# Row casts half a block earlier, x loaded in two steps around the first gathers, and part of the own products ahead of block 0

## What was changed

In block b, at slot 10, ACT now casts the rows of block b + 4; before, it cast those of block b + 3 at slot 0 of block b. DVE counts a row at slot 9 and makes its start at slot 10 (before: 8 and 9). SP loads all first row buffers (three of the four were issued by ACT before), x's first piece between them, and the other two pieces only when block 0's gathers have landed. Four of the 13 own groups and the first search for x's largest value run ahead of block 0; the other nine stand in its slots 1 to 9. The splits of x are moved: ACT's to slots 11, 13, 15 (from 13, 14, 15), DVE's first to 16 (from 15). No arithmetic is added or dropped.

```diff
...
 LAST_SLOTS = -(-LAST_P // SW)
 SEG = N // NB
 X_PIECES = ((0, 8), (8, 16), (16, NB))
-LARGEST_AT = (0, 2, 4)
+LARGEST_AT = (None, 2, 4)
 TOP_AT, SCALES_AT, SPREAD_AT = 5, 8, 12
-HIGH_AT, LOW_AT = (13, 14, 15), (15, 18, 20)
+HIGH_AT, LOW_AT = (11, 13, 15), (16, 18, 20)
 OWN = [(h, min(4, HS - h)) for h in range(0, HS, 4)]
+OWN_FIRST = 4
 EARLY_MOST = 48
 CHUNK_ENDS = (1, 3, 7, 11, 15, 19, 22, 24, NB)
 CHUNKS = list(zip((0,) + CHUNK_ENDS, CHUNK_ENDS))
...
             step(i)
 
 
-def load_inputs(sp, t, x, S):
+def load_inputs(sp, t, x, S, pieces):
     full = x[0:(NB - 1) * BN, :].rearrange("(b p t) f -> p b (t f)", p=P, t=2)
-    for k, (a, z) in enumerate(X_PIECES):
+    for k in pieces:
+        a, z = X_PIECES[k]
         if z == NB:
             sp.wait_ge(S["x_cleared"], 1)
         out = t["x"][:, 2 * a * F:2 * z * F].rearrange("p (b q) -> p b q", q=2 * F)
...
 
         @block.sync
         def _(sp):
-            load_rows(sp, 0)
-            load_inputs(sp, {"x": xf}, x, S)
+            for b in range(2):
+                load_rows(sp, b)
+            load_inputs(sp, {"x": xf}, x, S, range(1))
+            for b in range(2, ROW_RING):
+                load_rows(sp, b)
+            sp.wait_ge(win_in[0], 32)
+            load_inputs(sp, {"x": xf}, x, S, range(1, len(X_PIECES)))
 
             def start_values(b):
                 sp.wait_ge(S["starts_known"], b + 1)
...
                 start_of(b)
                 find_below(b + 2)
                 pick_rows(b + 2)
+            ready_own_weights()
             dve.wait_ge(S["consts"], CONSTS)
             dv.memset(total[:, :], 0.0)
             step(dv.tensor_copy(ebase[:, :], ebase_i[:, :]))
             for b in range(2, 4):
                 count_row(b)
                 start_of(b)
-            ready_own_weights()
+            largest(0)
             make_keys(0)
             for b in range(NB + 2):
                 u = b - 2
...
                         offset(u)
                     if s == 7 and 0 <= u < NB:
                         sums(u)
-                    if s == 8 and 1 <= b < NB - 3:
+                    if s == 9 and 1 <= b < NB - 3:
                         count_row(b + 3)
-                    if s == 9 and 1 <= b < NB - 3:
+                    if s == 10 and 1 <= b < NB - 3:
                         start_of(b + 3)
                     if s == 12 and 0 <= u < NB:
                         normalise(u)
...
 
             for b in range(4):
                 find_rows(b)
+            for m in range(OWN_FIRST):
+                turn_x(m)
+                if m >= 1:
+                    own_product(m - 1)
             turn_keys(0)
-            turn_x(0)
+            own_product(OWN_FIRST - 1)
             pe.wait_ge(S["starts_known"], 4)
             for b in range(NB + 2):
                 u = b - 2
...
                             pe.wait_ge(S["few_ready"], 2)
                             nc.tensor.matmul(few_ps[:, 1, 0:4], ones[0:1, :], few[0:1, :].bitcast(F32),
                                              start=True, stop=True).then_inc(S["few_out"], 1)
-                        if s < len(OWN):
-                            own_product(s)
-                        if s + 1 < len(OWN):
-                            turn_x(s + 1)
+                        if OWN_FIRST <= OWN_FIRST + s - 1 < len(OWN):
+                            own_product(OWN_FIRST + s - 1)
+                        if OWN_FIRST + s < len(OWN):
+                            turn_x(OWN_FIRST + s)
                     if s == 1 and 0 <= u < NB:
                         messages(u)
                     if s == 3 and 1 <= b < NB - 3:
...
                 a.activation(rows[b % 2][:, 0:HR + 1], (rows_i[b % ROW_RING] if b < LATE else late_rows_i)[:, :],
                              ACT.Identity, bias=shift[:, b:b + 1]).then_inc(S["rows_float"], 1)
 
-            for b in range(1, 4):
-                load_rows(act, b)
             act.wait_ge(S["eps_ready"], 1)
             a.activation(std[:, 0:1], eps[:, :], ACT.Sqrt)
             act.wait_ge(S["rows_ready"], 1)
...
             load_weights(act, {"wi": wi, "wj": wj, "we": we, "bi": bi, "bj": bje, "be": be_t[:, :]}, W0, b0, We, be, S)
             for b in range(2, 4):
                 float_rows(b)
-            x_turned(0)
+            for m in range(OWN_FIRST):
+                x_turned(m)
+                if m >= 1:
+                    own_out(m - 1)
             tables(0)
+            own_out(OWN_FIRST - 1)
             root_degrees(0)
             for b in range(NB + 2):
                 u = b - 2
...
                             early_sums(u)
                     if b < NB and s < slots(b):
                         pair_out(b, s)
-                    if b == 0 and s < len(OWN):
-                        own_out(s)
-                    if b == 0 and s + 1 < len(OWN):
-                        x_turned(s + 1)
-                    if s == 0 and 1 <= b < NB - 3:
-                        float_rows(b + 3)
+                    if b == 0 and OWN_FIRST <= OWN_FIRST + s - 1 < len(OWN):
+                        own_out(OWN_FIRST + s - 1)
+                    if b == 0 and OWN_FIRST + s < len(OWN):
+                        x_turned(OWN_FIRST + s)
+                    if s == 10 and b + 4 < NB:
+                        float_rows(b + 4)
                     if SL * b + s in HIGH_AT:
                         act.wait_ge(S["scale_ready"], 1)
                         split_high(HIGH_AT.index(SL * b + s))
```

## What the kernel has to compute

```python
# layer 0
h = x @ W + b_W;  xi, xj = jnp.split(h, 2, axis=-1)
xji = xj[src] + (edge_attr_128 @ W_e + b_We)
deg = segment_sum(ones(E), dst)
x1 = layernorm(x + xi + segment_sum(xji / (deg[dst][:, None] + 1e-6), dst))
# layer 1, with a self loop for each node
dinv = rsqrt(deg + 1)
out = segment_sum((x1 @ W1)[src] * (dinv[src] * dinv[dst])[:, None], dst) + b
y = leaky_relu(batch_norm(out) * gamma + beta)
result = layernorm(x1 + y)
```

## Where the time went without the edit

| quantity | value |
|---|---|
| median of 3 runs | 1037.52 us (1036.76 to 1038.27) |
| profiled execution, its own time | 1040.23 us |
| span of that profile | 1038.4 us |
| PE busy | 911.3 us (88%) |
| DVE busy | 705.9 us (68%) |
| ACT busy | 460.5 us (44%) |
| chain that ended last | PE 68%, DVE 17%, ACT 6%, issue 5% |
| granted clock of PE, mean | 0.975 of full speed |

### One profiled run, no edit

The page is one execution under the profiler, slowest core; times in us unless marked ns, Lnnn a source line. Parts: engine busy times, 40 slices in busy tenths (PEclk is TensorE's granted clock), DMA queues, the critical chain, the costliest instruction groups (busy, mean ns, idle before and its releaser), DMA issues.

```text
span 1038.4 us, 30938 instructions
## 1 busy us (share of the span) xinstructions
PE 911.3 (88%) x12235; PEld 798.3 (77%) x12235; DVE 705.9 (68%) x1638; ACT 460.5 (44%) x983; POOL 304.9 (29%) x401
## 2 busy tenths in 40 slices
PE   3857888888988888988889988899999999999995
PEld 2746777767877777877778877788998888888874
DVE  5877888887798888798777897779884211112245
ACT  2754545555545555545455445555554200000026
POOL 2112444223344324244222443233443101111200
PEclk9969889999899999999999999999999999999998
DMA  5308977876778666757557664766766797778835
GB/s 163 98 27 305 335 283 245 279 263 250 252 246 280 209 220 252 262 191 261 185 199 248 200 235 133 263 233 213 240 242 211 281 388 307 269 285 306 303 97 169
DMA packets 96765, 244.76 MB, mean 236 GB/s; under 512 B 42632, under 2 KB 64838, under 8 KB 90726
## 3 DMA queue, kind: packets, MB, share of 16 engines
q1 hardware_dynamic: 93718, 238.84, 66.0%
q0 software_dynamic: 1600, 3.28, 0.9%
q10 hardware_dynamic: 1296, 0.59, 0.3%
HBM read 183.82 MB, written 58.85 MB: 234 GB/s over the span
## 4 chain that ended last, share of the span: by engine, by line
PE 68%; DVE 17%; ACT 6%; issue 5%; DMA 1%; another core or an unknown queue 1%; ACTq 0%; POOL 0%; DVEq 0%
PE x_ps L860 19%; PE pair_ps L935 17%; PE pair_ps L842 11%; PE e_ps L879 10%; PE x_ps L868 8%; DVE key_oh L604 4%; DVE streams L624 3%; DVE lo_oh L601 2%; ACT counts L1041 2%; DVE zown L709 1%; PE pair_ps L944 1%; PE j_ps L965 1%; PE u_vps L1387 1%; DMA gsrc<-in_src,start_i 1%; DMA counts_kept<-counts 1%
## 5 line engine op out<-in xcount | busy, mean ns | idle before, releaser
L1041 ACT CAST counts<-pair_ps 128x784 bf16<-128x784 f32 x391 | 317.0, 816 | 319.4 <-PE pair_ps L842 309.9
L860 PE MATMUL x_ps<-counts,xsplit 128*128 128x256 bf16 (+1 forms) x2450 | 313.8, 275 | 2.1 <-issue 2.1
L601 DVE TENSOR_TENSOR lo_oh<-counter,lo_t 128x1024 bf16<-128x1024 bf16 x391 | 273.1, 698 | 36.5 <-PE pair_ps L842 31.5
L842 PE MATMUL pair_ps<-key_oh,lo_oh 128*128 128x100 bf16 x3128 | 210.8, 210 | 92.3 <-DVE key_oh L604 83.3
L842 PEld LDWEIGHTS pair_ps<-key_oh,lo_oh 128*128 128x128 bf16 x3128 | 179.5, 99 | 123.8 <-DVE key_oh L604 100.8
L860 PEld LDWEIGHTS x_ps<-counts,xsplit 128*128 128x128 f16 x2450 | 224.8, 99 | 33.8 <-issue 9.6
L604 DVE TENSOR_TENSOR key_oh<-counter,key_t 128x800 bf16<-128x800 bf16 x391 | 234.0, 598 | 0.0
L879 PE MATMUL e_ps<-streams 128*32 128x128 f32 x3528 | 108.7, 277 | 0.3 <-issue 0.3
L462 POOL TENSOR_SCALAR quot<-deg 128x2 f32<-128x2 f32 x25 | 5.7, 226 | 350.6 <-DVE junk L581 339.2
L868 PE MATMUL x_ps<-counts,zown 128*128 128x256 bf16 (+1 forms) x840 | 105.8, 269 | 0.0
L879 PEld LDWEIGHTS e_ps<-streams 128*32 128x32 f32 x3528 | 95.0, 111 | 5.2 <-issue 1.0
(11 more groups left out here) (179 smaller groups left out, 878.9 us busy)
## 6 DMA issues: line engine op xcount, KB each, us to landing
streams<-in_edge_attr SPq DMA_DIRECT2D x196, 576.0 KB
counts_kept<-counts SPq DMA_DIRECT2D x10, 1600.0 KB
streams<-counts_kept SPq DMA_DIRECT2D x6, 1600.0 KB, 6.6
counts<-counts_kept SPq DMA_DIRECT2D x4, 1600.0 KB, 6.6
counts_kept<-counts SPq DMA_DIRECT2D x2, 3136.0 KB
streams<-counts_kept SPq DMA_DIRECT2D x2, 3136.0 KB, 14.5
edst<-in_dst SPq DMA_DIRECT2D x196, 4.5 KB
streams<-in_x SPq DMA_DIRECT2D x3, 1024.0 KB, 6.3
```

Of the source, the lines that this page charges most:

```text
L601: dv.tensor_tensor(lo_oh[:, at % RING, :, :, :], counter[:, :, :].unsqueeze(1).to_broadcast([P, SW // 2, P, 2]), pairs(lo_t[b % 2][:, w]). ...
L842: last = nc.tensor.matmul(pair_ps[at % 2][:, half_of, col:col + KW], lo_oh[:, at % RING, w // 2, :, w % 2], key_oh[:, at % RING, w // 2, : ...
L860: last = nc.tensor.matmul(x_ps[:, 0, 0:n], xsplit[:, q // 2, q % 2, :], by_hi[:, q // 2, :], start=(q == 0), stop=(q == 2 * HS - 1))
L1041: a.copy(out.rearrange("p h (g n) -> p h g n", g=2), pair_ps[at % 2][:, :, 0:4 * KW].rearrange("p g (n h) -> p h g n", h=HI)[:, 0:HS]).the ...
```

## Timing with the edit

The changed kernel takes 943.30 us as a median of 4 runs (941.87 to 944.12), against 1037.89 us (1036.76 to 1038.48) of the kernel before. The profiled execution took 944.12 us.

A forecast was written before the change was run, and what follows sets the result against it. PE and DVE were taken to share the pace of a block from about block 3 on. From 1037.5 us, 62 for the blocks and 2 for the start came off, giving 973 us, range 956 to 994.

The forecast's parts named there:

- DVE's stall causes PE's gaps: At block starts: DVE loses 4.08 us before `find_below`, then PE runs dry for 1.85 and 1.40 us.
- What PE gets back in the blocks: From about block 3 on: PE's 66.2 us wait for one-hots mostly goes, about 62 us with the blocks outside.
- 6 us as a remainder: Over 19 blocks: 0.3 us a block of PE's one-hot wait stays, leaving 60 us of 66.2 gained.
- 2 us for the blocks outside: Blocks outside the profiled stretch: their gain raises 60 us to about 62.
- The start, put at 2 us net: Start of the kernel: 4 us gained from own groups, less some 2 us of ACT standing, net 2 us.
- groups of x's own product (own groups) moved ahead of block 0: At the start: three fewer behind slot 5, 7.0 us, but slots 10 to 12 still cost; counted as 4 us.
- a stall of ACT: Block 1's slot 10: needs a row load issued only at 76.93 us, so ACT may stand some 2 us.
- The cast in its new place and the later count cost nothing: In each block: the cast moves into ACT's slack; the later count is free, its gathers being used a block later.
- The rival of a slower end: Every block's slot 10: late row load, ACT holds counts' eviction, PE loses 4 us, about 1045 us; slower: chance 0.03.

## Review

### Why the prediction was wrong: the mechanism held, its size did not

The main cause of the outcome is that DVE, which runs its program in order, no longer stands still at each block's start waiting for ACT's cast of the `dst` rows. The cast moved alone took the kernel from 1038.45 to 953.43 us, 85.0 of the 94.6 us; with the cast early but DVE made to wait until ACT reached the cast's old place the kernel took 1024.34 us again (one run). The prediction named this mechanism and the direction, but gave 973 us (956 to 994) where 943.3 us was measured.

**DVE's stall causes PE's gaps: right.** The prediction said that DVE, standing still, falls behind with the one-hots and PE then runs dry. DVE had stood 4.08 us at the start of block 6, with one-hots for later slots still to build, and PE then ran dry for 1.85 and 1.40 us between slots 2 and 4. With the early cast both gaps are gone and 0.27 us is left; with the early cast kept and DVE made to wait they are back to the hundredth. The Trainium skill, PSUM — Partial Sum Buffer, section Engine vs sequencer instructions, says that the queues of ScalarE, VectorE and GpSimdE are strictly first in, first out; the trace of the kernel in which DVE was made to wait agrees: it stood 3.85 us before an operation of 0.29 us, and its next one-hots began only behind it.

**What PE gets back in the blocks, put at 62 us: too small, 86.2 us.** This is the step that failed: the term for the blocks was too small. It took PE's recorded wait for the one-hots between 100 and 700 us, 66.2 us, subtracted 6 us as a remainder and added 2 us for the blocks outside. Over the whole 631 us of the twenty blocks, the two rows of this wait were, in the kernel before:

```profile
PEld pair_ps L842 <- DVE key_oh L604: 86.2, 59, 4.6
...
PE pair_ps L842 <- DVE key_oh L604: 69.0, 59, 4.3
```

Three things were off; the 2 us for the blocks outside were near enough (69.0 - 66.2 = 2.8 us).

- The remainder was 2.5 us after the change, not 6.
- The matmuls' wait row, which the prediction used, counts too little. It fell by 66.5 us (69.0 to 2.5), and the row of the weight loads (PEld) for the same wait by 80.4 us (86.2 to 5.8). In nine late blocks, all at full clock, the two rows were 28.8 and 36.3 us before and gone after, and these blocks really became 34.35 us shorter (287.98 to 253.63): the truth lay between the rows, nearer the weight loads. The end of a matmul is modelled in this profile, so a part of the idle time may be counted as busy; that reason is not shown.
- The clock was left out. Four of the blocks before were granted 0.85 to 0.94 of full speed, and PE was busy in them for 9.1 us less once the gaps were closed; an estimated 7 us of this is the clock, as blocks at full clock lost about 0.5 us each too. A block that ran at 0.89 took 32.09 us before and 25.14 us at 1.00 after, 6.95 us less where its neighbours at full clock saved 3.9 to 5.1. The Trainium skill, TensorE: Matmul & The Clock Gate, section HAM oscillation — how this bites in real kernels, describes a PE that drops to the slow level at each of its recurring waits for a DMA and starts the next work slow. The trace agrees in part: the clock fell to 0.50 at 260 us behind waits for DVE of 0.60 and 1.84 us, but gaps of 0.60, 1.85 and 1.40 us one block earlier left it at 1.00, and it stood at 1.00 in sixteen of the twenty blocks.

Summed over the twenty blocks, 68.5 us came from PE's idle time and 17.7 us from its busy time, 86.2 us in all.

**The start, put at 2 us net: too small, 8.6 us.** With the reordered start alone the kernel took 1029.85 us against 1038.45. In the traces this kernel reached block 2 at 87.00 us against 94.42, the cast alone gave 2.2 us there, and the changed kernel had both, 9.9 us. The prediction had counted 4 us for groups of x's own product (own groups) moved ahead of block 0, and taken off 2 us for a stall of ACT. Both terms failed. First, a stall of ACT of 2 us was charged for a row load that block 1's slot 10 now needs, because the trace before had that load issued only at 76.93 us. After the change it is issued at 65.24 us, since what it stood behind had moved as well, and the cast that needs it runs with no wait:

```profile
65.24 0.42 SPq L297 DMA_DIRECT2D rows_i<-in_dst  x1
...
76.19 0.40 ACT L1138 ACTIVATE rows<-rows_i,shift 128x126 f32<-128x126 int32 x1
```

Second, the gain was put down to three own groups fewer behind slot 5, for 4 us. With those three groups put back the kernel took 945.80 against 943.30 us, with overlapping intervals, and its profiled execution had caught up before block 8: by the medians they are worth 2.5 us, and perhaps less. The other parts of the new start (x's search for the largest value partly ahead of block 0, ending at 31.6 instead of 34.2 us; the splits of x spread over every second slot; the order of the loads) were given nothing in the sum, and they hold most of the start's gain. Which of them does was not tried apart.

**The cast in its new place and the later count cost nothing: right.** ACT's busy time over the twenty blocks stayed (330.4 and 328.5 us). The two parts of the change measured alone add up to 93.6 of the 94.6 us, which leaves no more than about 1 us for the count.

**The rival of a slower end: did not come.** It had the load of the `dst` rows late in every block, so that ACT, waiting for it at slot 10, held the evictions of the counts, for about 1045 us. No wait of ACT for the rows' load appears in the changed kernel from 100 us on.

**What bounds the blocks now.** PE is busy for 252.92 of the 253.63 us of nine late blocks, and DVE waits for PE: by this trace a faster DVE or ACT would gain next to nothing there. No run tried it.

### What to carry to other kernels

When engines run in order and are coupled by a short ring, look for a small operation that waits for another engine in the middle of a stream that others need, and give its input half a stage more of lead; here 0.4 us of cast in the wrong slot cost 4 us of PE in each of twenty blocks. To size such a gain, compare the stage's length before with the busy time of the engine that will bound it after, and take PE's two wait rows (matmuls, weight loads) as a low and a high estimate, as they were here at full clock (28.8 and 36.3 us by the rows, 34.35 us measured); then ask whether the gaps also cost clock. Do not judge a load late by its old issue time when the change moves what it stands behind.

### What the hardware showed that was not expected

The granted clock is part of what a wait costs. Four of the twenty blocks with gaps at their start were granted 0.85 to 0.94 of full clock, three of them although no gap of PE there was longer than 1.95 us; another block, with gaps of 0.60, 1.85 and 1.40 us, had 1.00. With the gaps closed, every block from 113 us on had 1.00.

GpSimd's recorded busy time in the same twenty blocks rose from 220.7 to 242.9 us for the same 280 instructions. This does not come from DVE being denser: with the cast alone moved, DVE was just as dense (514.1 us busy in 547.1) and GpSimd showed 218.7 us. It goes with the count a slot later: the three kernels with the count at slots 9 and 10 show 12.0 to 12.1 us a block, also the one in which DVE was made to wait, and the three with it at slots 8 and 9 show 10.9 to 11.0 us. In the changed kernel the mean of `zscale` went from 1.32 to 2.41 us and that of the gather of `gsrc` from 0.95 to 1.59 us; the profile's times on GpSimd are rough. Why it is so was not tried, and it bounds nothing here.
